# Last blocks of a projection stage in another order, and the first gathers of the edge stage moved into it

### What is the reference?

```python
xn = layernorm(x)
q, k, v = xn @ Wq, xn @ Wk, xn @ Wv                 # 8 heads of 32
scores = sum(q[edge_dst] * k[edge_src]) / sqrt(32)   # per edge and head
attn = segment_softmax(scores, edge_dst)             # over the edges of a target
agg = segment_sum(attn * v[edge_src], edge_dst)
gnn = layernorm(agg @ Wo + xn) * gamma + beta
mq, mk, mv = split(xn @ Wqkv)                        # linear attention over all nodes
mix = layernorm((softmax_d(mq) * scale) @ (softmax_n(mk).T @ mv) @ Wout) * gamma2
x = x + gnn + mix
x = x + routed_ffn(layernorm(x))                     # half of the nodes
```

### Which lines change?

1. In the weights, edge keys and values now form group g = 0, edge queries and mix keys g = 1, mix values and mix queries g = 2. Each group has its own signal (`kv_made`, `mk_made`, `done`), and the copies of ScalarE and the work of VectorE are cut into parts accordingly; mix keys and mix values get semaphores of their own for their stores.
2. For the blocks from `TAIL` = 42 on, the first loop only makes edge keys and values (and XN and XB). Then follow, over the same seven blocks, a loop for group 1 and one for group 2, on every engine. The transposed inputs of the seven blocks stay in places of x (`XTT`, blocks 33 to 39 of `X`).
3. The turning and spreading of the column maxima moves from behind the last block to between the last loop's blocks.
4. GpSimd issues the 16 gathers of the first turn at the end of the first stage, behind all KV stores, into `FIRST`, which is the ring's first third and lies on blocks 0 to 32 of `X`; the edge stage's GpSimd loop starts with the second turn, and VectorE's products of the first turn wait for nothing in `kv_in`.

The diff, cut to its core:

```diff
+    TAIL = NB - 7
+    XTT = m.arena[:, 33 * D:40 * D].rearrange("p (u k t) -> p u k t", u=7, k=2)
+    xt = lambda b: XT[:, b % 2, :, :] if b < TAIL else XTT[:, b - TAIL, :, :]
+    FIRST = m.arena[:, 0:GROUP * KVW].rearrange("p (s c) -> p s c", s=GROUP)
...
         def _(sp):
...
                     sp.dma_start(m.kv_d[b * P:(b + 1) * P, :], KV[:, u, :]).then_inc(kv_out[u], 16)
...
+                    if b < TAIL:
+                        store_value(b)
+                        store_key(b)
...
                     sp.dma_start(m.xb_d[b * P:(b + 1) * P, :], XB[:, u, :]).then_inc(xb_out[u], 16)
...
+                    if b < TAIL:
+                        store_query(b)
                 tables(s)
+            for b in range(TAIL, NB):
+                store_key(b)
+            for b in range(TAIL, NB):
+                store_value(b)
+                if b > TAIL:
+                    store_query(b - 1)
+            store_query(NB - 1)
...
         def _(pool):
...
+            pool.wait_ge(xb_made, NB)
+            pool.wait_ge(rows_placed, SROWS)
+            for u in range(2):
+                pool.wait_ge(kv_out[u], 16 * len(range(u, NB, 2)))
+            for j in range(GROUP):
+                nc.gpsimd.indirect_dma_start(
+                    out=FIRST[:, j, :], out_offset=None, in_=m.kv_d[:, :],
+                    in_offset=bass.IndirectOffsetOnAxis(ap=m.SRC[:, j:j + 1], axis=0)).then_inc(first_in, 16)
+            pool.wait_ge(first_in, 16 * GROUP)
...
         def _(act):
...
+            def copy_mk(b):
+                u = b % 2
+                act.wait_ge(mk_made, b + 1)
+                nc.scalar.activation(m.QA[:, b * AW + AW:b * AW + AW + D], PP[:, u, 2 * D:3 * D], ACT.Copy)
+                need(act, maxed, b - 1)
+                if b >= 2:
+                    act.wait_ge(mk_out[u], b // 2 * 16)
+                nc.scalar.activation(MK[:, u, :], PP[:, u, 3 * D:4 * D], ACT.Copy).then_inc(mk_copied, 1)
...
+            for b in range(TAIL, NB):
+                copy_mk(b)
+            for b in range(TAIL, NB):
+                copy_mv(b)
+                if b > TAIL:
+                    exps(b - 1)
+            exps(NB - 1)
...
         def _(pe):
...
-                    need(pe, mk_copied, b - 1)
-                    need(pe, q_sub, b - 1)
-                    for g in range(3):
...
+                    products(b, 0, kv_made, kv_copied)
+                    if b < TAIL:
+                        products(b, 1, mk_made, mk_copied)
+                        products(b, 2, done, q_sub)
...
+            for b in range(TAIL, NB):
+                products(b, 1, mk_made, mk_copied)
+            for b in range(TAIL, NB):
+                products(b, 2, done, q_sub)
+                if b == TAIL + 2:
+                    pe.wait_ge(maxed, NB)
...
         def _(dve):
...
+            for b in range(TAIL, NB):
+                key_tops(b)
+            for b in range(TAIL, NB):
+                tops(b)
+                if b == TAIL + 3:
+                    dve.wait_ge(top_turned, 1)
...
+                if b > TAIL:
+                    query(b - 1)
+            query(NB - 1)
...
 def edge_phase(nc, m, a):
...
-            for i in range(TURNS):
+            for i in range(1, TURNS):
                 turn(i, i // 3, i % 3)
...
-                dve.wait_ge(kv_in[u * QUADS + q], k * 64 + 64)
+                need(dve, kv_in[u * QUADS + q], k * 64 + (64 if u else 0))
```

More of the change, by code:

```diff
@@ L195, in prepare_phase @@
         xn_out = [sem(f"p_xno{u}") for u in range(3)]
-        kv_out, mix_out = ([m.sem(f"{n}{u}") for u in range(2)] for n in ("p_kvo", "p_mixo"))
+        kv_out, mk_out, mv_out = ([m.sem(f"{n}{u}") for u in range(2)] for n in ("p_kvo", "p_mko", "p_mvo"))
+        kv_made, mk_made, mv_made, first_in = (sem(n) for n in ("p_kvm", "p_mkm", "p_mvm", "p_first"))
         xb_out, qs_out = (three_sems(n) for n in ("p_xbo", "p_qso"))
@@ L291, in _ @@
                 sp.wait_ge(kv_out[u], last)
-                sp.wait_ge(mix_out[u], 2 * last)
+                sp.wait_ge(mk_out[u], last)
+                sp.wait_ge(mv_out[u], last)
         @block.gpsimd
@@ L402, in _, with exps @@
+            def exps(b):
+                act.wait_ge(q_sub, b + 1)
+                nc.scalar.activation(QM[:, b % 3, :], QM[:, b % 3, :], ACT.Exp).then_inc(q_exp, 1)
+            for s in range(NB + 1):
+                if real(s):
+                    turned_copy(s)
+                b = s - 1
+                if 0 <= b < TAIL:
+                    copy_mv(b)
+                    copy_kv(b)
+                    copy_mk(b)
+                elif real(b):
+                    copy_kv(b)
                 if s % 5 == 2 and s // 5 + 1 < PARTS:
@@ L417, in _, with products @@
             nc.tensor.transpose(PX[0:TABS * SROWS, 1, 0:P], TABF.rearrange("p k r -> p (k r)"), m.ident[:, :]).then_inc(tab_turned, 1)
+            def products(b, g, made_here, taken):
+                need(pe, taken, b - 1)
+                if g == 2:
+                    need(pe, mv_copied, b - 1)
+                for k in range(2):
+                    ins = nc.tensor.matmul(PP[:, b % 2, g * 512:(g + 1) * 512], xt(b)[:, k, :],
+                                           m.WP[:, k, g * 512:(g + 1) * 512], start=(k == 0), stop=(k == 1))
+                ins.then_inc(made_here, 1)
             for s in range(NB + 1):
@@ L557, in tops, with key_tops @@
                 nc.vector.tensor_tensor(head(QM[:, b % 3, :]), q, over(QR[:, 0, :]), ALU.subtract).then_inc(q_sub, 1)
+            def key_tops(b):
+                u = b % 2
                 dve.wait_ge(mk_copied, b + 1)
@@ L622, in _ @@
             invert(0)
-            for s in range(NB + 3):
-                if real(s):
-                    normal(s)
+            for s in range(NB + 2):
+                for b in range(s + (s > TAIL), s + 1 + (s >= TAIL)):
+                    if real(b):
+                        normal(b)
                 if s % 5 == 1 and s // 5 + 1 < PARTS:
```

105 lines of the change are left out of this document (54 added, 51 removed).

### What does the profiler show before the change?

How to read it: one execution, slowest core, us unless ns; L and a number is a source line. 1 busy time by engine, 2 the same in 40 slices (tenths; PEclk the granted TensorE clock), 3 DMA queues, 4 the chain that set the end, 5 groups by cost and what they waited for, 6 DMA issues and landing times. The chain is left out here.

```text
span 1979.6 us, 34964 instructions
## 1 busy us (share of the span) xinstructions
PE 1727.2 (87%) x6870; PEld 1086.3 (55%) x6871; DVE 1384.0 (70%) x2695; ACT 1081.8 (55%) x2752; POOL 1007.0 (51%) x1091
## 2 busy tenths in 40 slices
PE   5998996789999899999999999999989799259997
PEld 2444443455555555555555555555554588155765
DVE  4756444888888888888888888888885499740111
ACT  2344333566666666666666666666664499302221
POOL 3111114776666666777667776667660244003432
PEclk9999997899999999999999999999996799659999
DMA  6554547888888888888888888888770388301110
GB/s 200 185 194 155 193 172 222 238 247 242 232 230 229 230 233 241 227 230 232 230 239 232 229 230 231 239 230 228 227 228 6 91 251 247 107 6 58 53 51 30
DMA packets 215237, 374.80 MB, mean 189 GB/s; under 512 B 33729, under 2 KB 139434, under 8 KB 215130
## 3 DMA queue, kind: packets, MB, share of 16 engines
q0 software_dynamic: 70592, 232.24, 40.8%
q1 hardware_dynamic: 140358, 138.18, 22.2%
q10 hardware_dynamic: 4212, 3.56, 0.7%
HBM read 311.05 MB, written 63.62 MB: 189 GB/s over the span
## 5 line engine op out<-in xcount | busy, mean ns | idle before, releaser
L823 POOL DMA_INDIRECT arena<-kv_rows,source x832 | 816.8, 982 | 356.2 <-issue 223.5
L967 PE MATMUL PACC<-arena 128*128 (+1 forms) x1664 | 596.0, 441 | 11.7 <-DVE PACC L1166 3.8
L953 PE MATMUL PQ<-block_rows,arena 128*128 x1664 | 515.4, 400 | 62.8 <-DVE arena L1092 58.8
L874 ACT ACTIVATE block_rows<-PACC x832 | 319.3, 384 | 372.4 <-PE PACC L973 306.1
L953 PEld LDWEIGHTS PQ<-block_rows,arena 128*128 128x128 f32 x1664 | 301.4, 193 | 121.8 <-issue 79.7
L967 PEld LDWEIGHTS PACC<-arena 128*128 128x128 f32 x1664 | 259.3, 193 | 56.8 <-issue 46.2
L1092 DVE TENSOR_TENSOR arena<-PQ,arena 128x1024 f32<-128x1024 f32 x208 | 253.9, 1221 | 37.5 <-DMA arena<-kv_rows,source 22.9
L1106 DVE TENSOR_TENSOR arena<-arena,PSM 128x1056 f32<-128x1056 f32 x208 | 259.1, 1246 | 27.8 <-PE PSM L1025 27.8
L449 PE MATMUL PP<-w_project,arena 128*128 128x512 f32 x588 | 265.9, 603 | 0.1
L1098 DVE TENSOR_REDUCE w_project<-arena 128x32 f32<-128x1024 f32 x208 | 251.9, 1212 | 0.0
L973 PEld LDWEIGHTS PACC<-arena 1*128 1x128 bf16 x832 | 75.6, 91 | 295.9 <-issue 295.9
(11 more groups left out here) (288 smaller groups left out, 1992.9 us busy)
## 6 DMA issues: line engine op xcount, KB each, us to landing
arena<-rel_rows SPq DMA_DIRECT2D x104, 256.0 KB
arena<-kv_rows,source POOLq DMA_INDIRECT x832, 3.9
kv_rows<-arena SPq DMA_DIRECT2D x49, 260.0 KB, 2.0
xn_rows<-arena SPq DMA_DIRECT2D x98, 128.0 KB, 2.2
w_project<-chunk_tables SPq DMA_DIRECT2D x52, 132.0 KB
mix_v_rows<-arena SPq DMA_DIRECT2D x49, 128.0 KB, 2.0
mix_k_rows<-arena SPq DMA_DIRECT2D x49, 128.0 KB, 1.9
xb_rows<-arena SPq DMA_DIRECT2D x49, 128.0 KB, 1.9
```

What stands on the lines that cost most here:

```text
L823: nc.gpsimd.indirect_dma_start(out=RING[:, u * GROUP + j, :], out_offset=None, in_=m.kv_d[:, :], in_offset=bass.IndirectOffsetOnAxis(ap=m. ...
L874: nc.scalar.activation(m.QA[:, ds(w // 4, AW)], PA[:, ds(bank(w % 4), AW)], ACT.Copy).then_inc(shut, 1)
L953: ins = nc.tensor.matmul(PQ[:, q % 2, j * D:(j + 1) * D], OHT[:, q // 2, 4 * (q % 2) + j, :], m.QA[:, ds(start, D)], start=True, stop=True)
L967: nc.tensor.matmul(PA[:, ds(bank(v % 4), AW)], OH[:, q // 2, 4 * (q % 2) + j, :], m.arena[:, ds(place + (4 * q + j) * KVW + D, AW)], start ...
```

### What were the times without the change?

| | |
|---|---|
| median of three runs | 1975.08 us (1963.52 to 1978.16) |
| profiled execution: time, span | 1981.36 us, 1979.6 us |
| TensorE busy, mean granted clock | 1727.2 us (87%), 0.946 |
| VectorE / ScalarE / GpSimd busy | 1384.0 (70%) / 1081.8 (55%) / 1007.0 (51%) |
| first stage | 0 to 318 us |
| edge stage | from 319.6 us to about 1590 |

### What did the forecast say?

TensorE bounds the first stage, TensorE and VectorE the edge stage's middle; the seam loses time waiting for gathers. Terms -12.5 + 1 = -11.5 us took 1975.1 to 1963.6, say 1964; range 1955 to 1976.

### What happened to the run time?

Change in run time: -0.79%.

The changed kernel takes 1959.7 us (median of 14 runs, 1945.9 to 1971.0) against 1977.2 for the kernel before in the same comparison (14 runs). The ratio is 0.9921, with a 95% interval of 0.9897 to 0.9945: 15.6 us less, between 10.9 and 20.4 (the two medians lie 17.4 apart). The forecast was 1964, or -11.5 us, so the time fell in the range. The sum behind it was less good than that: in the first pair of profiles the gain of one term was too small by 3 us or so, the cost of another by as much, and a gain of some us lies where I had said that nothing changes.

The account below looks back on a forecast made before the run.

Parts of the forecast that it names:

- Part one: Start of the edge stage: sixteen gathers leave it, so its first four turns save 12.5 us (9.0 to 15.0).
- First turn: Edge stage: rows lie ready, the first product needs only TensorE, and the second turn starts 7.9 us sooner (or 6.3).
- Second turn: Edge stage: its one wait for gathered rows goes, saving 2.9 us, or 1.7 at the steady pace.
- Third and fourth: Edge stage: these two turns together fall from 47.5 us towards two steady ones, saving 2.1 us, at least 1.
- Part two: End of the first stage: the last seven blocks in another order, with gathers beside their stores, cost +1 us.
- rival (a): Last seven blocks: stores land late beside the gathers, costing +5 to +9 us; total 1967 to 1975; chance 0.20.
- Landing, 2.5 us: Last seven blocks: time from a mix store's issue to its landing, giving key round trips of about 3.6 us.
- rival (b): Last seven blocks: waits for mix-key places halve TensorE's clock, 1.4 us more per group, up to 1983; chance 0.07.
- the same 1.5 us: Between first and edge stage: the barrier after VectorE's last copy takes as long as before (318.2 to 319.64).
- the change touches neither middle: Long middles of both stages: unchanged; only the seam between the stages and the first turns after it can gain.
- rival (c): Seam: all waits for gathered rows are recovered and the first stage ends earlier, -18 us, 1957; chance 0.13.
- The rule that spoke against the change: First stage: GpSimd DMA descriptors cannot be written while VectorE holds the shared port; at its hardest, sixteen gathers end 6.7 us later.

Follow-up runs that it names:

- the order alone: Changed kernel with its sixteen gathers put back at the head of the edge stage, last seven blocks still in the new order; ratio 1.0013 to the kernel before.
- the second profile: The changed kernel profiled once more with nothing altered; 49.67 us from the transposes to VectorE's first edge instruction, against 51.04 in its first profile.
- the three profiles with the changed kernel's first stage: Changed kernel profiled twice, and once with its relative rows loaded early (ratio 0.9921); 51.04, 49.67 and 52.11 us from the transposes to VectorE's first edge instruction.
- the kernel before with the early rows: Kernel before with SP's load of the next turn's relative rows moved ahead of two waiting loads; ratio 0.9962, 7.5 us less.

### Why was the prediction right, and where it was not?

**Part one, the gathers that leave the edge stage: right, in each of its steps.** Two pairs of profiles stand beside the terms. First turn: 7.9 us forecast, 9.1 and 7.9 measured (turn two from 28.29 to 19.23 and from 28.32 to 20.44 us). Second turn: 2.9 forecast, 3.1 and 2.4. Third and fourth: 2.1 forecast, 3.0 and 2.3. Together 12.5 forecast, 15.15 and 12.6 measured. The first product waited for TensorE, as forecast, and came at 9.2 us after the first edge instruction, not 8.4, because TensorE began its expansions 5.7 us after it, not 5.1. The second came 1.65 us behind it instead of 3.2, since by then TensorE had done that group too. Nothing waited for rows in the second turn.

**Part two, the last blocks: the mechanism stood in rival (a), and the sum had it too small.** The gathers began at 291.7 (290 forecast), the last one at 310.5 (all ended by 310 in the forecast), and the seventh key was copied at 301.4 (301). That far the schedule held. Then three things failed.

- *Landing, 2.5 us.* I took the output stage's stores under load. Beside gathers it was 3.3 for keys and 3.9 for values. The low end of 1.9 is about what the order alone showed, 1.7 to 1.8.
- *Which place is waited for.* I followed the round trips of the keys only. They cost 2.9 us of waits, but had TensorE's turning of the tops (L529, 305.13) only 0.3 us later than the order alone, counted from the transposes; in the second profile it was 1.3. The values have two places as well, come with the queries behind the keys, and VectorE's step on the queries (L632) waits for their copy, as TensorE's next group does for VectorE's (L635). There the stage lost the rest: 5.3 us of waits, a 1.9 us pause of TensorE, and its last two groups at half clock. That is a piece of rival (b), two groups where it needed nine, at 0.85 us each instead of 1.4; the second profile shows the stage late without it. My sign of being wrong, a granted clock under 1.00 before TensorE's last product, came in the first.
- *The barrier, "the same 1.5 us".* It is 3.07 to 3.08 in every kernel with the new order. SP's last rows, its timeline and its waits from 305 to 330 us, give the reason, though no run tests it:

```profile
319.94 1.55 SPq L273 DMA_DIRECT2D mix_q_rows<-arena  x2
SPq L317 <- DMA mix_q_rows<-arena: 1.1, 1, 1.1
```

The last store is issued only when VectorE is about to finish (its last copy is at 321.04), SP waits for it to land, and that landing now ends the stage; before, the last one was issued 2.1 us ahead of that copy. The order gains as much elsewhere, so this cost nothing in sum, but the forecast had neither.

The part cost 4.1, 2.7 and 5.2 us in the three profiles with the changed kernel's first stage, where +1 was forecast and +5 to +9 was rival (a)'s.

**The middle, "the change touches neither middle": wrong by 2 to 6 us in the profiles.** I read the steady turns by their mean alone, and ended the gain where the waits for gathers end. The list of ScalarE's waits in that stretch has the 25.9 us for the relative rows on its third line. It would have shown a load without margin there, beside gathers whose number and place I was changing.

**So the total was right partly by errors that cancel, which is luck:** by turn five -11.05 and -9.8 in the two pairs of profiles, against -11.5 forecast; then 2 to 6 us more in the steady turns. The number of rival (c), 1957, came nearer than the sum's, but not in its way: the stage ended later, not earlier. The chance of 0.84 for "within 1%" was fitting, with a measured 0.8%.

**The rule that spoke against the change: it acts, and it cost next to nothing.** In the changed kernel the sixteen gathers took 0.94 to 0.99 us each in the first stage, as the first ones in the edge stage do. But the mean of 982 ns in the earlier trace rows, which I spread over all gathers as 0.03 us each, comes from a few long ones. In the changed kernel 50 of the 832 gathers begin while VectorE is in L1175, a comparison of 1.22 us with both inputs in SBUF (the memory that the arena lies in; PSUM is the one that TensorE writes). They take 1.48 us on average; the other 782 take 0.95, those beside VectorE's products (L1183, one input in PSUM) too. One of the 50, on GpSimd's and VectorE's timelines:

```profile
600.24 1.72 POOL L914 DMA_INDIRECT arena<-kv_rows,source  x1 [0.30 <-issue]
599.92 1.23 DVE L1175 TENSOR_TENSOR arena<-iota_row,relative 128x1024 f32<-128x1024 f32 x1
```

The gather ends 0.81 us after VectorE's instruction (601.96 and 601.15), and each of the 50 ends 0.81 to 0.84 us after it: it waits for that instruction. In the first stage the instructions of this kind are short, 0.42 us (L642 on the keys, L623 on the queries): at most three of the sixteen gathers took more than 1 us, 1.16 at most (second profile, at 297.19, beside L642 from 297.11), and all sixteen together lost less than 0.4 us in any profile, not the 6.7 of the rule at its hardest. The Trainium skill, "SBUF — State Buffer", section "Who interferes with whom", has a VectorE instruction with two inputs in SBUF contend with a GpSimd instruction that reads SBUF; the traces agree. What slowed by microseconds beside the gathers were the stores.

### What carries over to other kernels?

Where gathers are moved beside stores, look at every ring of places whose reuse waits for a store, not only at the first one in order, and give the rings of that stretch as many places as it has blocks if memory is free: the stores stay late, but nobody waits. In a loop in steady state, read the list of waits of every engine for loads without margin, and ask on the issuing queue what stands ahead of such a load: here two waiting loads ahead of it held it for 15 us after its place was free. Measure a stage's tail from the last step that both kernels share, since the same work ahead of it ended between 271.4 and 277.0 us in the profiles here.

### What did the runs show of the hardware that I had not expected?

Stores of 128 KB landed after 1.7 to 1.8 us without gathers beside them and after 3.3 to 3.9 with them (265 GB/s for the core from 270 to 310 us); loads of 128 KB in the edge stage, at a DMA share of 0.81, took 5.3.

The clock of TensorE comes back at different times in executions of the same work. These are stretches of 5 us at the end of the edge stage (its last instruction ends at 1549 us in the kernel before, not near 1590), first of the kernel before, then of the kernel before with the early rows:

```profile
1502.33:1507.33 5.00, 5.00 (x12) 2.29 (x12) 3.17 (x5) 2.17 (x5) 0.00 (x0) 0.50 0.01 3
1517.33:1522.33 5.00, 4.12 (x11) 1.91 (x10) 2.20 (x5) 2.88 (x8) 0.00 (x0) 0.50 0.00 0
1532.33:1537.33 5.00, 5.00 (x13) 2.41 (x12) 0.00 (x0) 1.50 (x4) 0.00 (x0) 0.50 0.00 0
```

```profile
1492.71:1497.71 5.00, 5.00 (x13) 2.25 (x13) 3.07 (x5) 2.17 (x5) 0.00 (x0) 0.50 0.02 3
1507.71:1512.71 5.00, 4.04 (x11) 1.88 (x10) 2.21 (x5) 2.89 (x9) 0.00 (x0) 0.62 0.00 0
1512.71:1517.71 5.00, 4.98 (x20) 2.62 (x20) 2.05 (x2) 3.15 (x10) 0.00 (x0) 1.00 0.00 0
```

In both the clock falls after TensorE has paused (busy for 3.31 of the 5.00 us ahead of these stretches), and TensorE is then busy nearly without a break. In the second it is back at 1.00 some 20 us later; in the first it stays at 0.50 up to the next pause, 40 us on. From the first product of the last turn to the end of the span it takes 487 us in the second and 497 in the first. The changed kernel's own two profiles, the same program, differ in this too: the clock is back some 30 us after the fall in the second and not within 45 us in the first, and that stretch takes 492 and 495 us. Over the twelve profiles here it lies between 487 and 499. A single time of this kernel therefore says little below 10 us, whatever was changed.
